# Graph attention over three layers: order of the clears, lead of the head's fetches, place of the joined rows' write, number of filling products

**Profile.** How to read it: one execution, slowest core, us unless ns; L and a number is a source line. 1 busy time by engine, 2 the same in 40 slices (tenths; PEclk the granted TensorE clock), 3 DMA queues, 4 the chain that set the end, 5 groups by cost and what they waited for, 6 DMA issues and landing times.

```text
span 3931.0 us, 34602 instructions
## 1 busy us (share of the span) xinstructions
PE 2745.0 (70%) x8960; PEld 1960.4 (50%) x8960; DVE 2176.5 (55%) x5339; ACT 1569.4 (40%) x3374; POOL 2449.0 (62%) x2589
## 2 busy tenths in 40 slices
PE   2277777777778437777777777743777777778775
PEld 1155555555555325555555555532555555555553
DVE  4155556565566425656556656641555566556564
ACT  0144444444445214444444444421344444444442
POOL 5666666666663466666666666546666666666662
PEclk7555555555556555555555555555555555555555
DMA  5123233232322312323223232231232223223212
GB/s 195 44 70 117 81 101 94 82 109 81 107 88 79 104 44 76 110 81 116 81 86 101 89 109 78 83 104 44 62 101 73 89 73 99 75 73 101 70 59 89
DMA packets 131420, 345.96 MB, mean 88 GB/s; under 512 B 48155, under 2 KB 89007, under 8 KB 111651
## 3 DMA queue, kind: packets, MB, share of 16 engines
q1 hardware_dynamic: 45892, 282.18, 19.0%
q0 software_dynamic: 82496, 46.67, 7.6%
q10 hardware_dynamic: 2838, 14.91, 1.0%
HBM read 130.86 MB, written 212.74 MB: 87 GB/s over the span
## 4 chain that ended last, share of the span: by engine, by line
another core or an unknown queue 29%; ACT 19%; PE 17%; issue 16%; DVE 14%; POOL 2%; DMA 1%; SPq 1%; DVEq 0%; ACTq 0%; POOLq 0%
PE f_ps L576 8%; DVE U L1095 6%; PE f_ps L585 6%; ACT wide_ps L744 5%; ACT f_low L709 5%; ACT xT L700 4%; ACT up L755 4%; PE xT_ps L566 3%; DVE U L1080 2%; DVE rows L1018 2%; DVE lr L1029 1%; DVE mx L1047 1%; POOL edge_first L473 1%; DMA U<-fix_tab 1%
## 5 line engine op out<-in xcount | busy, mean ns | idle before, releaser
L462 POOL DMA_INDIRECT rows<-nf_tab,src_sb x2418 | 2281.7, 944 | 1223.7 <-issue 675.8
L576 PE MATMUL f_ps<-xT,w_edge 97*128 97x512 f32 x1212 | 1186.7, 1081 | 830.6 <-ACT xT L700 683.6
L585 PEld LDWEIGHTS f_ps<-w_out,lr 128*128 128x128 f32 x4836 | 1135.0, 324 | 646.8 <-issue 428.3
L1029 DVE TENSOR_TENSOR lr<-f_ps,f_low 128x512 f32<-128x512 f32 x606 | 413.8, 683 | 1446.1 <-ACT f_low L709 1143.7
L585 PE MATMUL f_ps<-w_out,lr 128*128 128x36 f32 (+1 forms) x4836 | 1036.5, 368 | 28.3 <-issue 15.3
L1095 DVE TENSOR_TENSOR_SCAN U<-wide_ps,U 128x272 f32<-128x272 f32 (+1 forms) x1224 | 795.8, 713 | 2.3 <-ACT wide_ps L744 1.8
L566 PE MATMUL xT_ps<-ident,rows 128*97 128x128 f32 x2418 | 679.2, 433 | 138.5 <-DVE rows L1018 132.1
L576 PEld LDWEIGHTS f_ps<-xT,w_edge 97*128 97x128 f32 x1212 | 308.6, 314 | 934.0 <-ACT xT L700 750.3
L722 ACT ACTIVATE sc<-f_ps 128x16 f32<-128x16 f32 x606 | 113.4, 187 | 1267.2 <-remote 1032.2
L566 PEld LDWEIGHTS xT_ps<-ident,rows 128*97 128x97 f32 x2418 | 519.0, 279 | 151.1 <-issue 137.0
L744 ACT ACTIVATE wide_ps<-e_dec 128x289 f32<-128x289 f32 (+1 forms) x612 | 399.7, 676 | 215.6 <-DVE U L1095 169.1
(11 more groups left out here) (141 smaller groups left out, 708.7 us busy)
## 6 DMA issues: line engine op xcount, KB each, us to landing
u_tab<-up SPq DMA_DIRECT2D x150, 1088.0 KB
rows<-nf_tab,src_sb POOLq DMA_INDIRECT x2418
first_st<-edge_first SPq DMA_DIRECT2D x48, 768.0 KB
ef_tab<-ef_new SPq DMA_DIRECT2D x32, 768.0 KB
ef_st<-ef_tab SPq DMA_DIRECT2D x32, 768.0 KB
edge_first<-first_st ACTq DMA_DIRECT2D x16, 768.0 KB
ef_st<-in_edge_attr_dram SPq DMA_DIRECT2D x16, 672.0 KB
U<-fix_tab SPq DMA_DIRECT2D x3, 1062.5 KB
```

Of the source, the lines that this page charges most:

```text
L462: eng.indirect_dma_start(rows[q % RING][:, c * K:c * K + D], None, nf_tab[:, :], bass.IndirectOffsetOnAxis(ap=src_sb[:, t:t + 1], axis=0)) ...
L576: eng.matmul(f_ps[n % 3][:, 0:grp_w(g) * P], w_edge[l][:, :], xT[y][0:K, 0:grp_w(g) * P], start=True, stop=True).then_inc(f_ready, 1)
L585: mm = eng.matmul(f_ps[n % 3][:, u * m:(u + 1) * m], lr[y][:, u * P:(u + 1) * P], w_out[l][:, 0:m], start=True, stop=True)
L1029: eng.tensor_tensor(lr[y][:, 0:w], f_ps[n % 3][:, 0:w], f_low[y][:, 0:w], ALU.max).then_inc(lr_ready, 1)
```

**Timings so far.**

- time, median of 3: 3933.05 us
- profiled execution: time, span: 3932.81 us, 3931.0 us
- busy: TensorE products, VectorE, ScalarE, GpSimd: 2745.0, 2176.5, 1569.4, 2449.0 us
- chain that ended last, by engine: unknown queue or core 29%, ScalarE 19%, TensorE 17%, issue 16%, VectorE 14%
- fetches of node rows (L462): 2418, 944 ns each, 2281.7 us busy
- store of the node table in the head, issued: at 14.41 us
- clears, issued by ScalarE's queue: 11.75 to 44.77 us
- bytes moved by DMA, 15 to 45 us: 382 to 407 GB/s
- granted clock of TensorE at 1260 to 1280, 1280 to 1290, 1290 to 1300 us: 1.00, 0.66, 0.73 of full

**Computes.**

```python
def _egat_layer(nf, ef, src, dst, W_ni, W_nj, W_fij, W_node, attn, bias):
    f_out = (nf @ W_ni)[src] + (nf @ W_nj)[dst] + ef @ W_fij + bias
    f_out = jax.nn.leaky_relu(f_out, 0.2).reshape(-1, H, D)
    e = jnp.einsum('ehd,hd->eh', f_out, attn)
    emax = jax.ops.segment_max(e, dst, num_segments=N)
    a = jnp.exp(e - emax[dst])
    a = a / jax.ops.segment_sum(a, dst, num_segments=N)[dst]
    m = (nf @ W_node).reshape(-1, H, D)[src] * a[:, :, None]
    return jax.ops.segment_sum(m, dst, num_segments=N), f_out
...
h = jnp.maximum(_layernorm(x), 0.0)
for l in range(3):
    nfh, efh = _egat_layer(nf, ef, src, dst, ...)
    nf, ef = nfh.mean(axis=1), efh.mean(axis=1)
return x + nf
```

**Patch.** Four things are changed. In layer 0 the fetches may run 20 groups ahead of the turning instead of 16. ScalarE's queue waits for the store of the node table (`tab_out`) before the clears. At a layer's end the write of the joined rows is issued after four of the first part's eight fetches instead of after all eight. After each edge product in the last ten groups of a layer TensorE issues five filling products instead of three.

```diff
-LEAD0 = 16
+LEAD0 = 20
+ZEARLY = 4
...
-KEEP_WARM = 3
+KEEP_WARM = 5
...
-                    def gather_z(a):
-                        for b in part_cols[a]:
+                    def gather_z(a, cols):
+                        for b in cols:
                             eng.indirect_dma_start(z[:, b * UR:(b + 1) * UR], None,
...
-                    gather_z(0)
+                    gather_z(0, part_cols[0][:ZEARLY])
                     eng.wait_ge(fix_clear, 16 * -(-NCOL * UR // FIXW))
                     eng.wait_ge(j, l * JS + JS)
                     eng.indirect_dma_start(fix_tab[:, :],
...
                                            ).then_inc(u_fixed, 16)
+                    gather_z(0, part_cols[0][ZEARLY:])
                     for a in range(1, NPART):
-                        gather_z(a)
+                        gather_z(a, part_cols[a])
...
                 eng.wait_ge(first_zero, 1)
+                eng.wait_ge(tab_out, 16)
                 for s in range(NS):
                     eng.dma_start(first_blk[:, s * SUP * D:(s * SUP + sup_w(s)) * D],
```

**Forecast.** The time was taken as the sum of a head, three edge loops and three layer ends, with the change acting on head and ends. Gains of 8 + 2 + 3 = 13 us off 3933 gave 3920 us, range 3903 to 3938 us.

**After the run.** The kernel needs nearly the same time, 0.18% more.

The changed kernel took 3938.17 us (median of 35 runs) and the kernel before 3930.62 us (35 runs); the ratio is 1.0018, with a 95% interval of 1.0013 to 1.0023. It is 7.5 us slower, where 13 us less were forecast. The profiled execution took 3939.78 us with a span of 3938.0 us; that of before had a span of 3931.0 us, so the two traces differ by about as much as the medians.

The account below looks back on a forecast made before the run.

Parts of the forecast that it names:

- the longer lead: Head of layer 0: fetching 20 groups ahead instead of 16 was taken as nothing in the sum.
- The layer ends: Layer ends: joined rows written 5.0 us sooner; 3.3 us won in each of two layers, 1.5 in the last, 8 us.
- The filling products: Last groups of each layer: five may hold the clock and fill more than TensorE's 1.3 us wait; net 2 us in all.
- The head: Kernel start: clears behind the node table start fetches some 10 us sooner, but counting stalls probably move forward; 3 us counted.
- The slower way that it named: Counting or first groups: earlier fetches and lead 20 add stalls, 22 us against 10 won; 3945 us, slower chance 0.13.
- The other terms: Layer ends 8 us, filling products 2 us and head 3 us, 13 us faster in all.

Follow-up runs that it names:

- run 20: Not a follow-up run: the words are from "run 20 fetches without a pause", GpSimd's fetching from 159.47 to 184.12 us in the kernel before.

**Why the prediction was wrong.**

The main cause of the slower time is the longer lead, some 16 us, which the prediction took as nothing in its sum. With the lead of 20 groups put back to 16 and all else left changed, the kernel took 3923.89 us, 0.9977 of the kernel before (0.9967 to 0.9987), while the changed kernel stood at 1.0018: that is 12 to 20 us for the lead by the two intervals. With the lead alone raised in the kernel before, it took 3948.96 us against 3933.43 us, ratio 1.0037. Both ways of isolating it agree.

What the longer lead does: at the start of layer 0 GpSimd has fetched 14 groups. With a lead of 16 it must stop soon (at 152.70 us in the kernel before) and then, from 159.47 to 184.12 us, run 20 fetches without a pause; with 20 groups it issued indirect transfers unbroken from 95.87 to 180.46 us. While it does so for longer than some ten us, the other engines go on only after long waits for which the trace shows no cause: the first turn started 9.6 us after the scan that released it, and ScalarE stood 9.24, 4.99 and 5.06 us before its next operations. The wait isn't for fetched rows, as these groups had been fetched long before. When fetching was held until the target rows had been spread, the first three groups came in time, but a run of fetches from 157.12 to 201.77 us followed, with a wait of 16.91 us in it, and the kernel still took 3941.50 us (ratio 1.0018). With the lead shortened to 12 in the kernel before, the run behind the first turn shrank by 8 fetches (9.9 us), group 4 passed 10.7 us sooner, and the kernel became faster, ratio 0.9980 (0.9967 to 0.9993). So the loop nearly stands until the lead is full, and a longer lead means a longer stand. The rows fetched ahead are never needed: the loop moves a group in some 5.8 us (1202.2 less 161.8 us over 180 groups of the kernel before), while GpSimd fetches one in 5.0 us and has to stop for the turning every three groups.

The steady loop has the same picture in small. In the kernel before GpSimd there fetches 12 columns in 15 us, stands 2.6 us and begins again, a turn of 17.3 us; and in each turn ScalarE has a wait of some 6.7 us. GpSimd's and ScalarE's timelines, then ScalarE's score copies over the whole kernel as its page has them (busy us and mean ns, then idle us before them and how much of it is "remote"):

```profile
729.47 0.94 POOL L462 DMA_INDIRECT rows<-nf_tab,src_sb  x1 [2.60 <-PE xT_ps L566]
...
729.22 0.18 ACT L722 ACTIVATE sc<-f_ps 128x16 f32<-128x16 f32 x1 [6.75 <-remote]
...
L722 ACT ACTIVATE sc<-f_ps 128x16 f32<-128x16 f32 x606 | 113.4, 187 | 1267.2 <-remote 1032.2
```

Between 400 and 1200 us GpSimd stopped 47 times and ScalarE had 46 waits of over 4 us, 309 us in all; 42 of them ended 2.2 to 2.4 us after GpSimd had stopped. So the 16 us of the lead are small beside the whole: 1032 us of ScalarE's idle time are put down to "remote" as these waits are. No run here changed the fetching of the steady loop or spaced the transfers out, so that they cost time there is not shown.

Point by point:

- The layer ends, where the write of the joined rows was moved forward, were forecast at 8 us: 3.3 in each of the first two layers and 1.5 in the last. The order of the write did bring the joined rows out 4.3 us sooner after the fetch into `u_end` (forecast 5.0; their sums weren't ready earlier, and GpSimd stood 1.00 us for them). In the last layer the stretch from that fetch to the end fell from 51.8 to 47.6 us, 4.2 us, more than forecast. In layers 0 and 1 the scatter started only 0.9 and 2.5 us sooner. GpSimd's idle time for the node values did vanish, but in layer 0 its fetches into `z` took 35.2 us from the first to the start of the last instead of 32.8 us. Of these two gains nothing can be seen a layer on: over the traces of all eight kernels the scatter started 1.3 us sooner on the mean with the early write, yet group 4 of the next layer passed 142.9 us after the fetch into `u_end` with it and 142.5 us with the late one. In the last layer, where no next layer follows, the early write was worth 3.4 us on the mean (48.5 against 51.9 us). So only that part of the term came about, some 3 of the 8 us. The move alone gave a ratio of 0.9990 (0.9981 to 1.0000), at most about 8 us, perhaps 4.
- The filling products were forecast at 2 us in all, and to hold the clock perhaps. At the end of layer 0 they hold it: the granted clock of three stretches of ten us was 1.00, 1.00 and 0.99, where it had fallen to 0.66 and 0.73. From the first of the 16 products at once to the fetch into `u_end` it took 62.3 us on the mean of twelve layer ends with three products after each edge product (57.9 to 66.6) and 60.6 us on the mean of twelve with five (57.9 to 66.5). That is 1.7 us a layer, 5 us in all, but twelve against twelve with this scatter don't set it apart from nothing, and no run changed the products alone.
- The head was forecast at 3 us: fetches 10 us sooner, most of it given back in the counting. Fetches started 7.4 us sooner and the counting ended 2.1 us sooner (ScalarE's first copy behind it at 93.76 instead of 95.90 us), because VectorE's stalls between counts moved forward too: it now stood 5.86, 8.00 and 9.38 us before steps at 42.74, 51.87 and 62.38 us. That was as argued. With the lead put back to 16 and the clears moved there came 3 us more, since GpSimd reached its limit 2.3 us earlier and the last scans ran without gaps: the first group passed at 156.6 instead of 161.8 us, 5.2 us sooner. With lead 20, taking the clears' move out cost 5.5 us by the ratios, 1.0032 against 1.0018, where anything from 0 to 11 us fits.
- "The longer lead I take as nothing" is the step that failed. The prediction had read the stalls in the counting as something that comes with fetches, and even named "the lead of 20" in its sentence on the slower side; but it priced the lead at zero in the sum, and in the sum tied the stalls to the counting instead of to any work that hangs on signals between engines. The slower way that it named, stalls from the earlier fetches and the lead for 22 us against 10 us won, had the right sign and a similar size for the lead, but got the smaller chance. The other terms, 13 us in all, came out near 9 us (3923.89 against 3933.43 us).

The price was to be read in the trace of before: GpSimd's run from 159.47 to 184.12 us stood beside waits of ScalarE of 4.38, 3.85 and 9.21 us for "remote", and groups 2 and 4 passed 23 us apart (166.5 and 189.7 us), where two groups take 12 us later on.

What stays open is why the others stand while GpSimd fetches. That it is the arrival of signals fits the late turn, the late copies and scans that space out to 1.40 us, but no record here shows where a signal was held. The bytes are not it: between 180 and 200 us of the changed kernel's trace the DMA engines were busy for 5% of the time. The Trainium skill, page "DMA: Bandwidth & Descriptors", section "Why a DMA increments its semaphore by 16 and not by 1", says that a transfer issued by GpSimd makes all 16 DMA engines post an increment whatever its shape. That would put a stream of increments beside those of the engines; no run here shows their path.

**What to carry to other kernels.**

A buffer that is filled further ahead isn't free even if memory has room: look at what the producer does to the others while it fills. Here a lead is paid at the filling, and could be repaid only if the consumer later ran faster than the producer; the loop needs 5.8 us for what is fetched in 5.0, and 12 groups did better than 16, and 16 better than 20. Shorter leads than 12 were not run. When long waits without a releaser stand beside an unbroken run of GpSimd transfers, shorten the run by a limit on the lead; the one pause that was tried only moved it. And sum such waits over the whole kernel before choosing where to work: here the steady loop holds far more of them than the start of the first layer.

**What the runs showed of the hardware.**

- Unbroken indirect transfers of GpSimd, one each 1.25 us, went with waits of 4 to 17 us between the other engines. The waits began 8 to 13 us after a run of transfers had begun and outlasted it by 2 to 6 us. In the steady loop, with runs of 15 us and pauses of 2.6 us, one wait of some 6.7 us stood in every turn of 17.3 us.
- A fetch reads 0.94 us busy, but they start 1.25 us apart. The Trainium skill, page "Perfetto Trace Analysis", section "GPSIMD Engine Instruction", advises to time GpSimd by the spacing of starts in place of the reported duration; the trace agrees, as the 5.0 us of a group of four shows.
- A gain of one or two us at the end of a layer was lost at the start of the next. The first group of the next layer passed anywhere from 85.8 to 104.4 us after the fetch into `u_end`, in the changed kernel at 104.4 and in the kernel before at 86.9 us; but group 4 passed at 141.1 to 144.2 us in all sixteen cases of the eight traces, with the early write or the late one. The pause of 3.6 us for the node values doesn't decide which: one trace without it had the first group at 85.8 us.
- Two chips ran the same kernel before at 3933.43 and 3974.15 us, 1.0% apart.
